# Attention stage of a macaron block: part copies two slots later, the last batch's zeros behind the layer norm's factors, the low part of the maxima ahead of the fourth batch's combination

## The chip, the core and the metric

The kernel runs on one core of a Trainium2 chip. The metric is the device time of one execution in microseconds (us), median of three runs. The engines are TensorE (PE; its weight loads are PEld), VectorE (DVE), ScalarE (ACT), GpSimd (POOL) and SyncE (SP, which only issues transfers here; its queue is SPq, and ACTq is ScalarE's queue of transfers). Each has its own list of instructions, and they wait for each other by semaphores.

## The reference

Eight sequences of 256 tokens with 128 features pass three sublayers:

```python
x = x + 0.5 * ffn(layernorm(x))         # 8 experts of width 352, top 2 of a softmax router
x = x + attention(layernorm(x))         # 16 heads of 8 features, rotary positions, ALiBi bias
x = x + 0.5 * ffn(layernorm(x))
```

with, for each token, `ffn = sum_k w_k * ((gelu(x W1_e) * (x V1_e)) W2_e) + bias` over its two experts e, and attention as softmax(q k^T * scale + bias) v, followed by a projection.

## The kernel before

The first feed-forward stage (to about 163 us) and the last one (from about 361 us) go over blocks of 128 tokens sorted by expert. Between them lies the attention stage, where all edits are. It runs batch by batch, b = 0 to 7, and each batch has 16 slots, s = 0 to 15. The order of every engine is written out by hand: a loop over b and s, with a list of conditions such as `if s == 8 and b >= 1`, in which each engine does its own share of the same slot. All engines take their list in order, and a wait holds what stands behind it.

What the engines do in slot s of batch b:

- TensorE computes the scores of batch b a second time, transposed and with the maxima's rows in them (`scores_2`, one per slot, lines 1704 and 1683), beside the first scores of batch b+1 (`scores_1`, line 1674), from which the maxima come. It also does the weighted values (line 1717, slots 5, 9, 13 and slot 1 of the next batch), the transposes, the values, queries and keys of batch b+2 and the projection of batch b-1 (line 1741, slot 8).
- ScalarE does the exponential of slot s (`attention_exp`, line 937), into a ring of three banks, and copies: `part(b + 2, 0)` and `part(b + 2, 1)` (line 919) round queries and keys of batch b+2 to their first and second bf16 level, `aT_copy` (line 948) is what the projection needs, `oT_copy` (line 944) what the output's transposes need, `ln2(b - 1)` (line 796) applies the second layer norm to batch b-1 in slot 10, and `ln_at` the attention's layer norm to a later batch. `max_high` (line 925) rounds the transposed maxima, and `max_row` (line 930) sends a row of them, high or low, from ScalarE's own queue; the next batch's second scores wait for both rows.
- VectorE finds the maxima (`row_max`, line 1333), rotates (`rotate_cos`, `rotate_sin`, lines 1319 and 1325), takes the low part of the maxima (`max_low`, line 1338), normalizes (lines 1342 and 1351), adds the projection (line 1357), computes statistics (lines 1028 and 1031), and adds a later batch's gathered expert rows (`combine`, line 1310).
- GpSimd does for each batch `split_qk` in three steps (lines 577, 580, 583): it sums the two rotated terms, then subtracts the first level, then the second. Step 1 waits for `part(.., 0)` and step 2 for `part(.., 1)`. Behind the three steps stand, in its list, `number_pairs(b - 1)` (line 563) and `rstd_of(2, b - 1, ..)`, the factors of the second layer norm (lines 532 to 537), for which `ln2` on ScalarE waits, and then scatters of rows (line 547). In batch 7 there are no parts to split; there `zero_scatter(1)` (lines 590 and 594) writes the zero rows that fill up the last stage's expert blocks.
- SyncE loads a batch's gathered rows (`grow`, 256 KB, lines 510 and 516), sends bias rows (`bias_row`, lines 474 to 487), and stacks the levels (`stack`, line 500, twelve transfers for a batch: six of level 0, four of level 1, two of level 2). The last stage's expert blocks are loaded at line 426, once the zeros and the scattered rows have landed.

Of the kernel before, what the change touches and what calls it, by code (L numbers as in the profile page):

```python
# [14 lines left out]
B, N, D = 8, 256, 128  # L15
# [110 lines left out]
def macaron(nc, x, small_w, w1, v1, w2, ffn_bias, proj_b, slopes, ident, dist, dist_t, rope, expert_ids,  # L126
            far, ones_rows, out):
    ctx = ExitStack()
    with ctx:
# [238 lines left out]
        def _(sp):  # L368
# [120 lines left out]
            def pairs(r, b):  # L489
                return yp[r][b * 2 * N:(b + 1) * 2 * N, :].rearrange("(k t p) d -> p k t d", k=2, p=P)  # L490
# [17 lines left out]
            for b in range(B):  # L508
                if b == 0:
                    sp.dma_start(grow, pairs(0, 2)).then_inc(g_landed, 16)  # L510
                    sp.wait_ge(rows_landed[1], 16 * 13)
                    for j in range(13):
                        bias_row(2, j)
                if b + 3 < B:
                    sp.wait_ge(comb[0], 4 * (b + 1))
                    sp.dma_start(grow, pairs(0, b + 3)).then_inc(g_landed, 16)
                if b + 2 < B:
                    stack(b + 2)
            blocks(1)
# [7 lines left out]
        def _(pool):  # L527
# [207 lines left out]
            for b in range(B):  # L735
                if b + 2 < B:
                    project_bias(b + 2)
                if b >= 2:
                    scatter2(b - 2, [2 * b - 4])
                if b == B - 1:  # L740
                    pool.wait_ge(s2_full, 16 * b + 7)
                    scatter2(b - 2, [2 * b - 3])
                    pool.wait_ge(s2_full, 16 * b + 12)
                    zero_scatter(1)
                if b + 2 < B:
                    for step in range(3):
                        if b == 0 and step == 2:
                            rstd_of(1, 3, 6, TB)
                        split_qk(b + 2, step)
                if b >= 1:  # L750
                    number_pairs(b - 1)
                    rstd_of(2, b - 1, 2 * b - 2, TB)
                if 2 <= b < B - 1:
                    scatter2(b - 2, [2 * b - 3])
                if b >= 1 and b + 3 < B:
                    rstd_of(1, b + 3, 2 * b + 6, TB)
                if b == B - 2:

                    pool.wait_ge(s2_full, 16 * (B - 2))
                    nc.gpsimd.memset(zero_rows2, 0.0).then_inc(zmem, 1)  # L760
                    pool.wait_ge(zmem, 7)
                    nc.gpsimd.iota(zero_rows2[:, :, D].bitcast(U32), [[1, ZG + 1]], base=SCRAP, channel_multiplier=ZR
                                   ).then_inc(numbered, 1)
                if b == B - 1:

                    pool.wait_ge(s2_full, 16 * (B - 1))
                    nc.gpsimd.iota(run[2][:, 0, :], [[REG, E]], base=0, channel_multiplier=0,
                                   allow_small_or_imprecise_dtypes=True).then_inc(numbered, 1)
                if b >= 1:
                    copy_again(b - 1)  # L770
# [18 lines left out]
        def _(act):  # L789
# [196 lines left out]
            for b in range(B):  # L986
                for s in range(16):
                    attention_exp(b, s)
                    if s == shift(b) and b + 2 < B:
                        xT_copy(1, b + 2, xT, psA[:, 0:N])  # L990
                    if s == (1 + shift(b) if b else 13) and b + 2 < B:
                        values(b + 2)
                    if s == 2 and b >= 1:
                        oT_copy(b - 1, 1)
                    if s == 7 and b == 0:
                        ln_at(2)
                    if s == (6 if b else 11) and b + 2 < B:
                        part(b + 2, 0)
                    if s == 7 and b >= 1:
                        aT_copy(b - 1)  # L1000
                    if s == (8 if b else 12) and b + 2 < B:
                        part(b + 2, 1)
                    if s == 15 and b == 0:
                        ln_at(3)
                    if s == 10:
                        oT_copy(b, 0)
                        if b >= 1:
                            ln2(b - 1)
                    if s == (max_slot(b) if b else 11) and b + 1 < B:
                        max_high(b + 1)  # L1010
                        max_row(b + 1, 0)
                        max_row(b + 1, 1)
                    if s == 13 and b >= 1:
                        xT_copy(2, b - 1, xT, psD[:, 0:N])
                    if s == 15 and b >= 1 and b + 3 < B:
                        ln_at(b + 3)
# [7 lines left out]
        def _(dve):  # L1024
# [399 lines left out]
            for b in range(B):  # L1424
                for s in range(16):
# [26 lines left out]
                        combine(0, 2)  # L1452
                    if s == 4 and b == 0:
                        combined_stats(2)
                    if s == (9 if b else 11) and b + 3 < B:
                        combine(0, b + 3)
                    if s == 11 and b >= 1:
                        normalize(b, 0)
                    if s == max_slot(b) and b + 1 < B:
                        max_low(b + 1)  # L1460
                    if s == 12 and b == 0:
                        normalize(b, 0)
                    if s == 12 and b + 3 < B:
                        combined_stats(b + 3)
# [393 lines left out]
```

## Time and profile before

| | before |
|---|---|
| median of 3 runs | 482.89 us (482.72 to 483.32) |
| profiled execution | 485.12 us, its span 483.3 us |
| mean granted TensorE clock | 0.958 |
| PE busy | 415.7 us, 86% |
| DVE busy | 303.8 us, 63% |
| POOL busy | 242.4 us, 50% |
| ACT busy | 234.7 us, 49% |

The span is what the profiler saw between the first and the last instruction; some 2 us lie around it. The busy shares are averages over three stages; the attention stage fills the stretch from 164 to 361 us, about 25 us for each batch.

### The profile page before, as it was taken

How to read it: one execution, taken by the hardware profiler on the slowest of the kernel's cores; microseconds unless marked ns; L12 is line 12 of the kernel's file. 1: busy time of each engine (PE TensorE's matmuls, PEld its weight loads, DVE VectorE, ACT ScalarE, POOL GpSimd, SP SyncE). 2: the span in 40 equal slices, each digit the busy share in tenths (PEclk: the TensorE clock that was granted, in tenths of full speed). 3: DMA queues.
4: the chain of work that ended last, by engine and by line, in shares of the span. 5: the costliest groups of instructions: out<-in, count | busy, mean ns of one | idle time of the engine just before them, and what ended most of it. 6: DMA issues, size and time to landing. Idle time of an engine off the chain costs nothing.

```text
span 483.3 us, 11942 instructions
## 1 busy us (share of the span) xinstructions
PE 415.7 (86%) x3959; PEld 353.0 (73%) x3959; DVE 303.8 (63%) x909; ACT 234.7 (49%) x568; POOL 242.4 (50%) x342
## 2 busy tenths in 40 slices
PE   1999996999999797889797889888858999999890
PEld 0888885989999664667575667666538999989880
DVE  3777978455677582776677586756615575544662
ACT  3744551544534555453656556555544544444441
POOL 7567788556543333232726254524330766684441
PEclk9999999899999997998999899999887999999997
DMA  8971121334442233020303111210021123324422
GB/s 233 298 109 50 52 73 38 79 78 114 96 102 65 58 73 90 17 72 14 96 19 81 32 44 48 54 39 15 23 82 35 56 78 84 104 69 115 142 75 79
DMA packets 52640, 37.21 MB, mean 77 GB/s; under 512 B 5890, under 2 KB 49634, under 8 KB 52450
## 3 DMA queue, kind: packets, MB, share of 16 engines
q1 hardware_dynamic: 47142, 25.52, 22.1%
q0 software_dynamic: 4784, 10.54, 6.5%
q8 instruction: 34, 0.56, 0.5%
q10 hardware_dynamic: 656, 0.40, 0.4%
q14 instruction: 24, 0.20, 0.1%
HBM read 14.98 MB, written 12.96 MB: 58 GB/s over the span
## 4 chain that ended last, share of the span: by engine, by line
PE 40%; DVE 9%; issue 8%; ACT 6%; DMA 6%; POOL 5%; SPq 3%; ACTq 2%; POOLq 0%; DVEq 0%
PE bank L1571 6%; PE bank L1717 4%; PE bank L1553 3%; DVE nm L1333 3%; PE bank L1564 3%; PE bank L1555 3%; PE bank L1554 3%; PE bank L1674 3%; PE bank L1683 3%; PE bank L1704 3%; POOL yp L554 3%; ACT stage L937 2%; DMA qk_rows<-wd 2%; ACTq L930 2%; DMA yp<-scr,dest 2%
## 5 line engine op out<-in xcount | busy, mean ns | idle before, releaser
L554 POOL DMA_INDIRECT yp<-scr,dest x77 | 75.2, 977 | 88.5 <-ACT scr L830 77.6
L1333 DVE TENSOR_REDUCE nm<-bank 128x2 f32<-128x512 f32 x128 | 83.7, 684 | 31.7 <-PE bank L1683 31.0
L937 ACT ACTIVATE stage<-bank 128x512 f32<-128x512 f32 x128 | 73.5, 596 | 57.2 <-PE bank L1683 52.6
L1209 DVE TENSOR_TENSOR scr<-bank,scr 128x352 f32<-128x352 f32 x77 | 44.0, 571 | 49.2 <-ACT scr L843 48.4
L1683 PE MATMUL bank<-near_slopes,near_ints 96*128 96x64 bf16 x1024 | 74.1, 195 | 0.0
L1683 PEld LDWEIGHTS bank<-near_slopes,near_ints 96*128 96x128 bf16 x1024 | 67.2, 99 | 7.9
L1571 PE MATMUL bank<-wd,scr 128*128 (+1 forms) x462 | 64.9, 277 | 1.3 <-ACT scr L823 1.3
L1553 PE MATMUL bank<-wu,xbT 128*128 x154 | 57.9, 376 | 6.8 <-DVE scr L1209 4.1
L823 ACT ACTIVATE scr<-bank 96x128 f32<-96x128 f32 x77 | 21.0, 273 | 84.6 <-DVE scr L1192 83.2
L1571 PEld LDWEIGHTS bank<-wd,scr 128*128 128x128 f32 (+1 forms) x462 | 58.0, 192 | 1.9 <-issue 1.7
L1704 PE MATMUL bank<-qk_rows 128*128 128x256 bf16 x256 | 50.7, 284 | 6.2 <-DMA qk_rows<-wd 3.0
L1674 PE MATMUL bank<-qk_rows 126*128 126x256 bf16 x256 | 49.5, 279 | 6.4 <-DVE nm L1333 4.6
L1555 PE MATMUL bank<-wu,xbT 128*128 x154 | 50.9, 330 | 0.0
L1554 PE MATMUL bank<-wu,xbT 128*128 x154 | 50.7, 329 | 0.0
L843 ACT ACTIVATE scr<-bank 128x352 f32<-128x352 f32 x77 | 35.7, 464 | 20.1 <-PE bank L1555 15.7
L1717 PE MATMUL bank<-stage,vaug 128*9 128x256 f32 x512 | 37.6, 416 | 4.0 <-ACT stage L937 3.8
L1564 PE MATMUL bank<-idn,scr 128*128 128x128 f32 (+1 forms) x231 | 38.7, 277 | 2.3 <-ACT scr L830 2.1
L1553 PEld LDWEIGHTS bank<-wu,xbT 128*128 128x128 f32 x154 | 30.0, 195 | 8.3 <-issue 8.1
L547 POOL DMA_INDIRECT xs<-qk_rows,pos x28 | 28.9, 1031 | 10.6 <-issue 10.3
L1704 PEld LDWEIGHTS bank<-qk_rows 128*128 128x128 bf16 x256 | 20.6, 101 | 18.0 <-issue 6.7
L1564 PEld LDWEIGHTS bank<-idn,scr 128*128 128x128 f32 (+1 forms) x231 | 28.4, 138 | 6.4 <-issue 4.9
L1192 DVE COPY scr<-bank 128x256 f32<-128x256 f32 x77 | 31.9, 414 | 1.3 <-PE bank L1564 1.2
(225 smaller groups left out, 803.0 us busy)
## 6 DMA issues: line engine op xcount, KB each, us to landing
qk_rows<-lev SPq DMA_DIRECT2D x96, 64.0 KB
scr<-xs SPq DMA_DIRECT2D x77, 64.5 KB, 1.8
stage<-yp SPq DMA_DIRECT2D x8, 256.0 KB, 3.3
scr<-yp SPq DMA_DIRECT2D x6, 256.0 KB, 3.3
stage<-in_w SPq DMA_DIRECT2D x8, 176.0 KB, 4.8
stage<-in_v SPq DMA_DIRECT2D x8, 176.0 KB, 5.4
xs<-qk_rows SPq DMA_DIRECT2D x3, 451.5 KB, 11.7
yp<-scr,dest POOLq DMA_INDIRECT x77
```

Of the source, the lines that this page charges most:

```text
L554: nc.gpsimd.indirect_dma_start(out=yp[PHASE[n]][:, :], out_offset=bass.IndirectOffsetOnAxis(ap=dest[:, n:n + 1], axis=0), in_=ysb[:, n % Y ...
L937: nc.scalar.activation(probs[:, g % RING, kt, 2 * (hp % 2):2 * (hp % 2) + 2, :], psS2[(b * 16 + j) % 3][:, :].rearrange("p (h n) -> p h n" ...
L1333: nc.vector.tensor_reduce(nm[:, qt, 2 * hp:2 * hp + 2], psS1[i % 2][:, :].rearrange("p (h n) -> p h n", h=2), AX.X, ALU.max, negate=True). ...
L1553: nc.tensor.matmul(dst, hi, moving(n, a), start=True, stop=False)
L1554: nc.tensor.matmul(dst, lo, moving(n, a), start=False, stop=False)
L1555: nc.tensor.matmul(dst, hi, moving(n, a + 2 * F), start=False, stop=True).then_inc(done, 1)
L1564: i = nc.tensor.transpose(ph[n % len(ph)][0:w, k * P:(k + 1) * P], hid[:, n % 2, f:f + w], idn[:, :])
L1571: i = nc.tensor.matmul(ph[n % len(ph)][:, 3 * P:4 * P], hTs[0:w, n % 2, k * P:(k + 1) * P], wd[0:w, bass.ds(experts[n], 1), k, :].rearrang ...
L1674: nc.tensor.matmul(o[:, j * N:(j + 1) * N], qs[b % RING][0:S1_ROWS, h, qt * P:(qt + 1) * P], ks[b % RING][0:S1_ROWS, h, :], start=(j == 0) ...
L1683: i = nc.tensor.matmul(o[:, :, at:at + LW], near_ints[:, x, a, :], near_slopes[:, 2 * hp:2 * hp + 2, :], start=False, stop=(a == LQ - 1))
L1704: nc.tensor.matmul(o[:, a * N:(a + 1) * N], ks[b % RING][0:S2_ROWS, h, kt * P:(kt + 1) * P], qs[b % RING][0:S2_ROWS, h, :], start=(a == 0) ...
L1717: m = nc.tensor.matmul(psO[j * VW:j * VW + HD + 1, (g % 2) * N:(g % 2 + 1) * N], vaug[:, b % RING, kt, 4 * g + j, :], probs[:, (4 * b + g) ...
```

## The change

On ScalarE, `part(b + 2, 0)` goes from slot 6 to slot 8 and `part(b + 2, 1)` from slot 8 to slot 10, for batches 1 to 5. On GpSimd, in batch 7, `zero_scatter(1)` and its wait go from ahead of the numbering and the factors to behind them, and the wait for slot 11's second scores (`s2_full`) is dropped. In batch 0 the load of batch 3's rows goes ahead of the bias rows of the third ring buffer on SyncE, `combine(0, 3)` goes from slot 11 to slot 12, behind `max_low(1)`, on VectorE, and `max_row(1, 1)` goes from slot 11 to slot 12, behind the exponential of that slot, on ScalarE.

```diff
@@ SyncE
             for b in range(B):
                 if b == 0:
                     sp.dma_start(grow, pairs(0, 2)).then_inc(g_landed, 16)
+                if b + 3 < B:
+                    sp.wait_ge(comb[0], 4 * (b + 1))
+                    sp.dma_start(grow, pairs(0, b + 3)).then_inc(g_landed, 16)
+                if b == 0:
                     sp.wait_ge(rows_landed[1], 16 * 13)
                     for j in range(13):
                         bias_row(2, j)
-                if b + 3 < B:
-                    sp.wait_ge(comb[0], 4 * (b + 1))
-                    sp.dma_start(grow, pairs(0, b + 3)).then_inc(g_landed, 16)
                 if b + 2 < B:
                     stack(b + 2)
@@ GpSimd
                 if b == B - 1:
                     pool.wait_ge(s2_full, 16 * b + 7)
                     scatter2(b - 2, [2 * b - 3])
-                    pool.wait_ge(s2_full, 16 * b + 12)
-                    zero_scatter(1)
...
                 if b >= 1:
                     number_pairs(b - 1)
                     rstd_of(2, b - 1, 2 * b - 2, TB)
+                if b == B - 1:
+                    zero_scatter(1)
@@ ScalarE
                     attention_exp(b, s)
+                    if s == 12 and b == 0:
+                        max_row(1, 1)
...
-                    if s == (6 if b else 11) and b + 2 < B:
+                    if s == (8 if b else 11) and b + 2 < B:
                         part(b + 2, 0)
                     if s == 7 and b >= 1:
                         aT_copy(b - 1)
-                    if s == (8 if b else 12) and b + 2 < B:
+                    if s == (10 if b else 12) and b + 2 < B:
                         part(b + 2, 1)
...
                         max_high(b + 1)
                         max_row(b + 1, 0)
-                        max_row(b + 1, 1)
+                        if b:
+                            max_row(b + 1, 1)
@@ VectorE
-                    if s == (9 if b else 11) and b + 3 < B:
+                    if s == 9 and b >= 1 and b + 3 < B:
                         combine(0, b + 3)
                     if s == 11 and b >= 1:
                         normalize(b, 0)
                     if s == max_slot(b) and b + 1 < B:
                         max_low(b + 1)
                     if s == 12 and b == 0:
+                        combine(0, b + 3)
                         normalize(b, 0)
```

## Rows read from the trace of the kernel before

**Rows 1.** The page, its first part: busy us of each engine, share of the span.

```profile
PE 415.7 (86%) x3959; PEld 353.0 (73%) x3959; DVE 303.8 (63%) x909; ACT 234.7 (49%) x568; POOL 242.4 (50%) x342
```

**Rows 2.** The waits: who waited for whom, us in total, times, longest.

```profile
ACT lev L919 <- POOL scr L577: 15.7, 6, 3.9
...
ACT stage L937 <- DVE wd L1338: 4.1, 2, 2.9
```

**Rows 3.** Timeline of SyncE, batch 0: start us, us, line, transfer.

```profile
177.72 0.73 SPq L516 DMA_DIRECT2D scr<-yp  x1
180.51 8.18 SPq L500 DMA_DIRECT2D qk_rows<-lev  x12
```

**Rows 4.** Timeline of batch 0; idle before it and its releaser stand in brackets.

```profile
169.07 1.14 DVE L1310 SCALAR_TENSOR_TENSOR xres<-scr,wts,xres 128x128 f32<-128x128 f32 x4 [0.67 <-DMA scr<-yp]
...
180.93 1.73 DVE L1310 SCALAR_TENSOR_TENSOR xres<-scr,wts,xres 128x128 f32<-128x128 f32 x4 [1.20 <-DMA scr<-yp]
...
182.69 0.42 DVE L1338 TENSOR_TENSOR wd<-bank,wd 16x256 bf16<-16x256 f32 x1
...
183.75 0.60 ACT L937 ACTIVATE stage<-bank 128x512 f32<-128x512 f32 x1 [2.87 <-DVE wd L1338]
...
186.46 0.90 ACT L796 ACTIVATE scr<-xres,nmr,rstd 128x128 f32<-128x128 f32 x2
```

**Rows 5.** Timeline of batch 2, slots 8 to 13, all engines.

```profile
229.25 2.59 DVE L1333 TENSOR_REDUCE nm<-bank 128x2 f32<-128x512 f32 x4
...
230.66 0.63 ACT L919 ACTIVATE lev<-scr 128x512 bf16<-128x512 f32 x1 [2.80 <-POOL scr L577]
...
232.10 0.71 PE L1741 MATMUL bank<-wsm,scr 128*128 128x128 f32 x4 [0.99 <-ACT scr L948]
...
232.55 0.63 ACT L919 ACTIVATE lev<-scr 128x512 bf16<-128x512 f32 x1
...
233.26 1.16 POOL L583 TENSOR_TENSOR lev<-scr,lev 128x512 bf16<-128x512 f32 x1 [0.74 <-ACT lev L919]
...
235.28 0.60 ACT L937 ACTIVATE stage<-bank 128x512 f32<-128x512 f32 x1 [1.50 <-PE bank L1683]
...
236.12 0.20 POOL L537 TENSOR_TENSOR nmr<-nmr,rstd 128x2 f32<-128x2 f32 x1
...
236.34 0.88 ACT L796 ACTIVATE xn<-xres,nmr,rstd 128x128 f32<-128x128 f32 x2
...
238.13 1.05 PE L1717 MATMUL bank<-stage,vaug 128*9 128x256 f32 x16
```

**Rows 6.** Chain that ended last: the maxima's rows of batches 2 and 4.

```profile
239.16 3.52 DMA qk_rows<-wd
...
290.68 2.52 DMA qk_rows<-wd
```

**Rows 7.** Timeline of batch 7 and the start of the last stage.

```profile
349.53 0.30 DVE L1031 BATCH_NORM_AGGREGATE mv<-bst 128x2 f32<-128x6 f32 x2
...
351.01 0.97 POOL L590 DMA_INDIRECT xs<-qk_rows,zpos  x1 [1.93 <-PE bank L1683]
...
355.30 0.88 ACT L796 ACTIVATE xn<-xres,nmr,rstd 128x128 f32<-128x128 f32 x2 [3.79 <-POOL nmr L537]
...
357.40 14.91 SPq L426 DMA_DIRECT2D scr<-xs  x10
...
362.76 0.52 PE L1543 MATMUL bank<-idn,scr 128*128 128x128 f32 x3 [0.38 <-issue]
```

**Rows 8.** Timeline of ScalarE in batch 1, exponential 10.

```profile
207.80 0.60 ACT L937 ACTIVATE stage<-bank 128x512 f32<-128x512 f32 x1 [2.58 <-PE bank L1683]
```

**Rows 9.** Windows: stretch, its us, busy of PE PEld DVE ACT POOL, PEclk, DMA share, GB/s.

```profile
203.00:207.00 4.00, 3.97 (x38) 2.65 (x38) 2.86 (x9) 1.69 (x3) 2.96 (x7) 0.57 0.36 94
...
222.00:243.00 21.00, 17.15 (x235) 13.21 (x233) 16.24 (x46) 12.06 (x25) 9.91 (x18) 1.00 0.24 65
...
270.00:275.00 5.00, 5.00 (x59) 3.60 (x57) 2.47 (x7) 2.02 (x4) 2.06 (x2) 0.83 0.05 16
```

## The prediction

> **What bounds the kernel now.** I read the page first. Over the whole span TensorE is busy 86% and VectorE 63% [rows 1], so the question is not which engine is full but which wait ends last where the edits are. All four edits lie in the attention stage, from about 164 to 361 us. The waits by engine come next [rows 2]: ScalarE stood still 15.7 us in six places for the GpSimd addition of line 577, and 4.1 us in two places for the low part of the maxima (line 1338). Then I followed the timeline of batch 0 [rows 3, 4], one steady batch (batch 2, rows 5; batches 3, 4 and 5 repeat it within 0.1 us in these steps), and batch 7 [rows 7]. The chain of waits runs through the same steps, and ends each batch at the transfer of the maxima's rows [rows 6]. In short, in a steady batch the order is: VectorE's row maxima and rotation, the GpSimd addition, ScalarE's part copy, an exponential, TensorE, and at the batch's end the maxima's rows. ScalarE, GpSimd and VectorE take their instructions in the written order, so an instruction that waits holds everything behind it.
>
> **Part copies two slots later (batches 1 to 5).** In batch 2 ScalarE stood still 2.80 us before the first part copy at 230.66, because line 577 was not done. Behind it stood the exponential of slot 7 and the copy that the projection needs, and TensorE's projection started 0.99 us late, at 232.10 instead of 231.11 [rows 5]. With the part copy behind exponential 8, the exponentials of slots 7 and 8 and the copy for the projection lie before it, and the first part copy still starts at about 230.66, since GpSimd isn't earlier. VectorE is no help to more: its four row maxima run to 229.25 + 2.59 = 231.84 [rows 5]. So the projection and all behind it come 0.99 us earlier. That is the gain.
>
> The price is in the second part copy. It goes from behind exponential 8 to behind exponential 10. Exponential 10 started at 235.28 [rows 5]; 0.99 earlier is 234.29, and ScalarE's next instruction follows 0.5 us later, so the second copy starts at about 234.8, where it started at 232.55. GpSimd's last subtraction (line 583) waits for it, and queued behind that on GpSimd are the numbering and the four operations of the layer norm's factors of batch b-1 (lines 532 to 537). ScalarE waits for these factors in slot 10 too, with two applications of the layer norm (line 796), which stand right behind the second part copy and the output copy. Before: second copy starts 232.55, line 583 at 233.26, line 537 ends at 236.12 + 0.20 = 236.32, line 796 starts at 236.34 [rows 5]. So from the start of the second copy to line 796 there are 236.34 - 232.55 = 3.79 us, of which nothing showed, because exponentials 9 and 10 and the output copy lay in them. After: 234.8 + 3.79 = 238.59. Only the output copy (0.6 us) lies in it now. ScalarE stands still some 2.6 us there, in place of the 2.80 us in slot 6, and everything behind line 796 (exponentials 11 and 12, the maxima's high part, both row transfers) starts 238.59 - 236.34 = 2.25 us later than before. The weighted values of slot 13, which started at 238.13 [rows 5], need exponential 11. The wait moved from a place where TensorE lost 0.99 us to one where it loses it all.
>
> Batches 4 and 5: +2.25 each. In batch 2 the maxima's rows took 3.52 us (batch 3 likewise), against 2.52 in batch 4 [rows 6]; SyncE issued a 256 KB load of gathered rows beside them there, and in batch 4 none. With the rows 2.25 us later that load is mostly done. The gain lies between 0 and the 1.0 us of difference; I take 0.8, nearer the full difference since the load keeps its place: +1.45 each. SyncE's stacking transfers of the later two levels go out some 2.3 us later, and land some 2 us before the next batch's first scores; I cost them at nothing, 0 to +1 in all if that cover is thin.
>
> Batch 1: the longest ScalarE stall, 3.9 us [rows 2], was the same copy, and the projection gains about 1.0 too. But there ScalarE waited 2.58 us for TensorE before exponential 10 at 207.80 [rows 8], while TensorE ran near half its clock: granted 0.57 of full speed (1.2 of 2.4 GHz for most of it) from 203 to 207 [rows 9]. So ScalarE has slack there. If the slow stretch stays, the second copy starts at 207.80 + 0.5 - 0.99 = 207.3 and line 796 at 207.3 + 3.79 = 211.1, which is 2.3 late; an estimated 1.5 of it is slack, and 0.8 is lost. If the earlier projection keeps the clock up, TensorE's work ahead of exponential 10 shortens by up to 1.7 us (below), line 796 starts near 209.5, and the batch keeps its gain. Bounds -1.0 to +0.8, value -0.5, since the idle that precedes the slow stretch is what shrinks.
>
> **Batch 0: rows of batch 3 loaded ahead of the bias rows, low part ahead of the combination.** SyncE issued the load of batch 3's gathered rows only at 177.72, behind thirteen bias-row transfers, and the combination in VectorE stood 1.20 us for it until 180.93 [rows 3, 4]. Behind the combination (1.73 us) came the low part at 182.69, and only then could ScalarE, which had been held 2.87 us at the low part's row transfer, do exponential 12 at 183.75 [rows 4]. After: the load goes out as soon as the first combination ends, 169.07 + 1.14 = 170.2 [rows 4], ten microseconds before its use, and ScalarE does exponential 12 at about 181.5, 2.3 us earlier. The transfer of the low part is issued 1.0 us earlier, and VectorE no longer stands 1.20 us. What is late next: the layer norm of batch 3. Its statistics follow the combination; with the low part (0.42) moved ahead, and 1.20 us of idle less that wait for the high part which comes first now (some 0.4), they come 0.6 to 0.8 us earlier, GpSimd's factors likewise, and line 796 at 186.46 [rows 4], which stood behind the delayed exponentials and not the factors, becomes about 185.6. So -0.9; bounds -2.3 (exponential 12's whole shift) and -0.5.
>
> On SyncE the thirteen bias rows start at 170.7 instead of 165.9, so they end near 182.5, and the twelve stacking transfers (8.18 us, from 180.51 [rows 3]) run 182.6 to 190.8 and land near 193. They are wanted in slot 4 of batch 1, near 193.5 after the gain. Cover 0.5 us: cost 0, and +1.5 if a landing is slow.
>
> **Batch 7: zeros behind the factors.** ScalarE stood 3.79 us for the factors of batch 6 and started line 796 at 355.30; the zero scatters held GpSimd from 351.01 [rows 7]. The statistics are ready at 349.53 + 0.30 = 349.83, and the factors take 1.6 us, so they end near 351.5 and attention's end moves 3.7 us ahead. But the zeros now start behind the factors, near 352.0, about 1.0 us later. SyncE's first expert load came 357.40 - 351.01 = 6.39 us behind the first zero scatter [rows 7]: now 358.4, and with three loads landed TensorE's first transposes of the last stage can run at 361.3, where they ran at 362.76 [rows 7] behind attention's end. So the gain is 1.4, not 3.7. Bounds -3.5 (zeros don't gate) and 0.
>
> **The clock.** The granted clock fell to half after stretches in which TensorE idled: in 203 to 207 (0.57) behind the stall of batch 1, and in 270 to 275 (mean 0.83) behind the waits at the end of batch 3. In 222 to 243 it stayed full although TensorE was idle for 21 - 17.15 = 3.85 us in short gaps [rows 9]. Where TensorE is busy throughout, a slow stretch costs 4 x (1 - 0.57) = 1.7 us [rows 9]. After the change a gap of about 2.3 us stands before the weighted values of slot 13 in each of batches 2 to 5. A slow stretch behind it costs from nothing (where TensorE then waits for the maxima's rows anyhow) to 1.7 us. I take three such stretches at 0.9, less the one of batch 3 that was there (1.7): +1.0; bounds -1.7 to +5.1 (all four in full, less that one). The Trainium skill says in "TensorE: Matmul & The Clock Gate", section "What's actually happening", that the default state is throttled and activity releases the throttle. By that rule each of the four gaps would be paid for with a slow stretch, and the result would be that of the third rival; the rows from 222 to 243 show that short gaps alone need not be followed by one.
>
> **The sum.** -0.9 (batch 0) - 0.5 (batch 1) + 2 x 1.45 + 2 x 2.25 - 1.4 (batch 7) + 1.0 (clock) = +5.6 us. The profiled execution took 485.12 us for a span of 483.3, 2.2 over the median of 482.89; differences inside the span carry over, so 482.9 + 5.6 = 488.5 us.
>
> **Rivals.** (1) Faster: the new wait does not bind. It decides on whether the 3.79 us chain behind the second part copy ends before ScalarE has other work done; that needs exponential 10 and the output copy to cover it, or the factors not to stand behind line 583. Then each steady batch gains 0.4 (the output copy, delayed by the part copy) to 0.99: -0.9 - 0.5 - 4 x 0.4 - 1.4 = -4.4, 478.5 us; 476 with the full 0.99. Against it stands the order in which line 583 and line 537 follow each other in rows 5, with 3.1 us from one to the end of the other, and ScalarE starting 0.02 us behind it. (2) Middle: the ends gain more than I take (batch 0 -2.3, batch 7 -3.0, batch 1 -1.0, clock 0): -2.3 - 1.0 + 7.4 - 3.0 = +1.1, 484.0 us. (3) Every gap is followed by half clock and it falls on the start of the next batch: 4 x 1.7 on the +4.6 of the sum without its clock term: +11.4, 494.3 us. (4) The stacking transfers of batch 2 land late and batch 1 pays: +1.5 on the forecast, within its own width.
>
> **How the numbers follow.** Forecast with rival 4 (486 to 492 us): 0.66. Rival 1: 0.11. Rival 2 (483.5 to 486): 0.10. Rival 3 (over 492): 0.13. Faster by more than 0.2%, about what a measurement of this kernel can tell from no change: 0.12. Within 0.2% (481.9 to 483.9): 0.05. Slower: 0.83. The range takes in rival 2 and most of rival 3 and leaves out rival 1 and the tail above 494: 484.0 to 494.0.
>
> **What would show it.** Right: in batches 2 to 5 ScalarE's stall for line 577 is gone or under 0.5 us, and a new one of 2 to 3 us stands before line 796 with line 537 as what ended it, four times; line 583 starts 2.2 us later against the projection; the combination of batch 3 has no wait for its load; line 796 of batch 6 has no stall, and TensorE waits a few microseconds for its first expert rows. Wrong: line 796 follows the output copy at once in the steady batches (rival 1), or granted clock near 0.5 after each slot 13 (rival 3), or VectorE waiting in slot 4 of batch 1 for longer than before (rival 4).

## The result, and the profile after

The changed kernel takes 488.62 us, median of 10 runs, where before took 482.79 us in the same comparison: ratio 1.0135, 95% interval 1.0105 to 1.0166. It is slower by 5.8 us, and 488.5 had been forecast. The ratios leave out runs over 1.5% above their kernel's fastest, and the medians are of all runs, so the two can differ by up to 0.6%. Its profiled execution took 486.47 us for a span of 484.7, only 1.4 us over that of before. The two profiles differ by less than the medians for a reason outside the change: from 80 to 90 us, in the first feed-forward stage, the granted TensorE clock was 0.83 before and 1.00 after, and the attention stage began 2.6 us earlier after (first exponential at 161.7 instead of 164.3 us). So I compare stretches that begin at the first exponential.

The windows of before, then of after; columns as in [rows 9].

```profile
80.00:90.00 10.00, 7.07 (x42) 6.93 (x43) 6.80 (x22) 2.78 (x8) 6.89 (x13) 0.83 0.21 44
165.00:325.00 160.00, 136.56 (x1793) 102.53 (x1789) 110.84 (x303) 86.28 (x175) 62.19 (x103) 0.95 0.20 54
```

```profile
80.00:90.00 10.00, 6.91 (x47) 5.69 (x47) 3.35 (x9) 4.07 (x14) 7.27 (x13) 1.00 0.30 60
165.00:325.00 160.00, 134.31 (x1710) 101.38 (x1707) 105.65 (x290) 83.49 (x168) 60.07 (x100) 0.90 0.19 51
```

In the 160 us of the attention stage TensorE got 0.90 of full speed instead of 0.95: 31 us at half clock in place of 17. The first part of the page and the waits of after show where it stood still (lines are 1 higher on ScalarE and GpSimd, 4 higher on VectorE, 5 higher on TensorE than before):

```profile
PE 414.9 (86%) x3959; PEld 352.1 (73%) x3959; DVE 300.9 (62%) x909; ACT 235.0 (48%) x568; POOL 243.2 (50%) x342
...
DVE wd L1342 <- ACT wd L926: 18.7, 8, 3.6
...
POOL lev L584 <- ACT lev L920: 13.9, 5, 2.8
ACT xn L797 <- POOL nmr L538: 13.5, 5, 2.7
...
PE bank L1722 <- ACT stage L938: 11.4, 6, 2.5
...
PE bank L1548 <- DMA scr<-xs: 8.1, 4, 3.8
...
ACT lev L920 <- POOL scr L578: 3.7, 6, 0.6
```

ScalarE's wait for the first addition fell from the 15.7 us of [rows 2] to 3.7, and in its place it waits 13.5 us, in five places of up to 2.7, for the layer norm's factors. The 4.1 us for the low part are 2.5. TensorE's weighted values waited 3.8 us for exponentials in one place before; they wait 11.4 in six places now.

The same place as [rows 5], batch 2 of after, timeline of all engines:

```profile
224.97 0.63 ACT L920 ACTIVATE lev<-scr 128x512 bf16<-128x512 f32 x1 [0.63 <-POOL scr L578]
225.25 0.69 PE L1746 MATMUL bank<-wsm,scr 128*128 128x128 f32 x4
...
228.42 0.60 ACT L938 ACTIVATE stage<-bank 128x512 f32<-128x512 f32 x1 [1.51 <-PE bank L1688]
228.91 0.62 ACT L920 ACTIVATE lev<-scr 128x512 bf16<-128x512 f32 x1
...
229.61 1.16 POOL L584 TENSOR_TENSOR lev<-scr,lev 128x512 bf16<-128x512 f32 x1 [2.77 <-ACT lev L920]
...
232.46 0.20 POOL L538 TENSOR_TENSOR nmr<-nmr,rstd 128x2 f32<-128x2 f32 x1
232.69 0.88 ACT L797 ACTIVATE xn<-xres,nmr,rstd 128x128 f32<-128x128 f32 x2 [2.67 <-POOL nmr L538]
...
234.10 1.48 PE L1722 MATMUL bank<-stage,vaug 128*9 128x256 f32 x16 [2.48 <-ACT stage L938]
```

The projection (line 1746) has no wait in front of it: the 0.99 us are gained. The first part copy keeps a wait of 0.6 us, a little over the 0.5 that the prediction allowed. From the second part copy (228.91) to the layer norm (232.69) there are 3.78 us, where before had 3.79, but ScalarE now has only its output copy to do in them and stands still 2.67 us. The weighted values behind it start 2.48 us late, and run at a lower clock (1.48 us instead of 1.05).

Batch 0, ScalarE's and VectorE's timeline of after, to be held against [rows 4]:

```profile
178.59 0.42 DVE L1342 TENSOR_TENSOR wd<-bank,wd 16x256 bf16<-16x256 f32 x1 [1.19 <-ACT wd L926]
179.04 1.29 DVE L1314 SCALAR_TENSOR_TENSOR xres<-scr,wts,xres 128x128 f32<-128x128 f32 x4
...
179.22 0.60 ACT L938 ACTIVATE stage<-bank 128x512 f32<-128x512 f32 x1 [0.66 <-ACT wd L926]
...
183.29 0.88 ACT L797 ACTIVATE scr<-xres,nmr,rstd 128x128 f32<-128x128 f32 x2 [1.00 <-POOL nmr L538]
```

The combination has no wait for its load, and ScalarE's 2.87 us are 0.66. What is late next is the layer norm, as forecast. From the first exponential it starts 183.29 - 161.7 = 21.6 us on; before it was 186.46 - 164.3 = 22.2. VectorE's idle 1.19 us stayed: it waits now for the high part instead of the load, where the forecast had some 0.4.

Batch 7 and the start of the last stage, all engines, against [rows 7]:

```profile
355.53 0.88 ACT L797 ACTIVATE xn<-xres,nmr,rstd 128x128 f32<-128x128 f32 x2
355.96 1.09 POOL L591 DMA_INDIRECT xs<-qk_rows,zpos  x1 [0.53 <-issue]
...
361.57 8.19 SPq L426 DMA_DIRECT2D scr<-xs  x9
...
364.86 0.87 PE L1548 MATMUL bank<-idn,scr 128*128 128x128 f32 x3 [3.77 <-DMA scr<-xs]
```

The 3.79 us before the layer norm are gone, and TensorE gives them back: it stands 3.77 us for the first expert rows, which can't be loaded before the zeros have landed.

The times by step, from one profiled execution each. A step runs from one projection's start (line 1741 before) to the next; the first begins at the first exponential, the last ends at the last stage's first transposes (line 1543):

| step | before | after | difference | forecast |
|---|---|---|---|---|
| first exponential to projection in batch 1 | 38.72 | 37.08 | -1.6 | -1.9 |
| batch 1 to 2 | 29.07 | 26.45 | -2.6 | -0.5 |
| batch 2 to 3 | 24.84 | 26.25 | +1.4 | +1.45 |
| batch 3 to 4 | 26.62 | 27.84 | +1.2 | +1.45, less clock |
| batch 4 to 5 | 24.07 | 27.58 | +3.5 | +2.25, plus clock |
| batch 5 to 6 | 21.13 | 25.77 | +4.6 | +3.25, plus clock |
| batch 6 to 7 | 19.16 | 19.12 | 0.0 | 0 |
| batch 7 to the last stage | 14.84 | 13.05 | -1.8 | -1.4 |
| sum | 198.4 | 203.1 | +4.7 | +5.6 |

(The forecast of a batch is from layer norm to layer norm; from projection to projection the 0.99 us appear once, as a gain in the first step and as a loss from batch 5 to 6.)

One profile of before is a weak base for the first two rows. Two kernels below (batch 7's edit alone, and the zeros early in the kernel before) are the same as before up to batch 7. They took 66.3 and 66.0 us for the first two steps together, where this profile of before took 67.8; from batch 6 to 7 they took 20.3 and 19.2. In the four steps from batch 2 to 6 they took 96.5 us both, before 96.7. A second profile of the changed kernel has 64.2 us in the first two steps and 107.6 in the four, this one 63.5 and 107.4.

### The profile page after: what moved, and what is told of

It is laid out like the page before. It is cut to its first block, busy times and chain, and to the rows that moved or that the text cites. A ratio compares the mean times of both kernels' runs of the same rounds, so it can differ in the third digit from the quotient of the medians.

```text
span 484.7 us, 11942 instructions
## 1 busy us (share of the span) xinstructions
PE 414.9 (86%) x3959; PEld 352.1 (73%) x3959; DVE 300.9 (62%) x909; ACT 235.0 (48%) x568; POOL 243.2 (50%) x342
## 4 chain that ended last, share of the span: by engine, by line
PE 32%; POOL 12%; issue 12%; DVE 10%; DMA 6%; ACT 4%; ACTq 1%; SPq 1%; POOLq 0%; DVEq 0%
POOL yp L555 6%; DVE nm L1337 5%; PE bank L1722 4%; PE bank L1576 4%; PE bank L1679 3%; PE bank L1688 3%; PE bank L1709 3%; PE bank L1558 2%; PE bank L1569 2%; PE bank L1560 2%; PE bank L1559 2%; DVE scr L1329 2%; DMA scr<-xs 2%; DMA yp<-scr,dest 2%; ACT stage L938 1%
## 5 line engine op out<-in xcount | busy, mean ns | idle before, releaser
L1688 PE MATMUL bank<-near_slopes,near_ints 96*128 96x64 bf16 x1024 | 75.4, 197 | 0.0
L1688 PEld LDWEIGHTS bank<-near_slopes,near_ints 96*128 96x128 bf16 x1024 | 68.6, 101 | 8.7
L1213 DVE TENSOR_TENSOR scr<-bank,scr 128x352 f32<-128x352 f32 x77 | 40.2, 522 | 48.3 <-ACT scr L844 46.6
L1709 PE MATMUL bank<-qk_rows 128*128 128x256 bf16 x256 | 52.5, 292 | 2.9 <-DMA qk_rows<-wd 2.4
L1722 PE MATMUL bank<-stage,vaug 128*9 128x256 f32 x512 | 37.1, 411 | 11.6 <-ACT stage L938 11.4
L1569 PE MATMUL bank<-idn,scr 128*128 128x128 f32 (+1 forms) x231 | 38.1, 274 | 2.2 <-ACT scr L831 1.8
L548 POOL DMA_INDIRECT xs<-qk_rows,pos x28 | 29.2, 1042 | 10.3 <-issue 10.0
```

The lines of the kernel that those rows point to most:

```text
L1569: i = nc.tensor.transpose(ph[n % len(ph)][0:w, k * P:(k + 1) * P], hid[:, n % 2, f:f + w], idn[:, :])
L1688: i = nc.tensor.matmul(o[:, :, at:at + LW], near_ints[:, x, a, :], near_slopes[:, 2 * hp:2 * hp + 2, :], start=False, stop=(a == LQ - 1))
L1709: nc.tensor.matmul(o[:, a * N:(a + 1) * N], ks[b % RING][0:S2_ROWS, h, kt * P:(kt + 1) * P], qs[b % RING][0:S2_ROWS, h, :], start=(a == 0) ...
L1722: m = nc.tensor.matmul(psO[j * VW:j * VW + HD + 1, (g % 2) * N:(g % 2 + 1) * N], vaug[:, b % RING, kt, 4 * g + j, :], probs[:, (4 * b + g) ...
```

## The experiments

Each was compared with the kernel before on the same chip, five rounds. The medians of before moved between 481.0 and 482.4 us from chip to chip (482.8 in the comparison above), so the ratios count.

**The part copies alone.**

```diff
@@ the kernel before, ScalarE
-                    if s == (6 if b else 11) and b + 2 < B:
+                    if s == (8 if b else 11) and b + 2 < B:
                         part(b + 2, 0)
...
-                    if s == (8 if b else 12) and b + 2 < B:
+                    if s == (10 if b else 12) and b + 2 < B:
                         part(b + 2, 1)
```

> The kernel before with nothing changed but the two part copies (slots 8 and 10 in batches 1 to 5). Theory (the second copy holds GpSimd's last subtraction and the layer norm's factors behind it, and ScalarE stalls for them): all of the loss and none of the two gains, 5.6 + 0.9 + 1.4 = +7.9 us on before, about 490.7 us; ScalarE stands 2 to 3 us before the layer norm of slot 10 in five batches. Rival (the loss is made in batch 0 or batch 7, or by slow stretches of the clock behind them): within 2 us of before or faster.

Measured: 489.51 us, ratio 1.0242 (1.0191 to 1.0293), against 480.96 of before there. The forecast was +7.9 us. So the loss, 8.6 us between the medians and 9 to 14 by the interval of the ratio, is all in the copies. From batch 2's projection to batch 6's the profile has 107.7 us, as much as the changed kernel. The waits of this kernel:

```profile
ACT xn L796 <- POOL nmr L537: 17.3, 6, 3.8
...
POOL lev L583 <- ACT lev L919: 13.9, 5, 2.8
...
ACT lev L919 <- POOL scr L577: 3.7, 6, 0.6
```

Five of the six waits before line 796 are the new ones; the one of 3.8 is batch 7's, which this kernel still has.

**The part copies undone.**

```diff
@@ the changed kernel, ScalarE
-                    if s == (8 if b else 11) and b + 2 < B:
+                    if s == (6 if b else 11) and b + 2 < B:
                         part(b + 2, 0)
...
-                    if s == (10 if b else 12) and b + 2 < B:
+                    if s == (8 if b else 12) and b + 2 < B:
                         part(b + 2, 1)
```

> The changed kernel with both part copies back in slots 6 and 8, so batch 0's and batch 7's edits alone. Theory: -0.9 - 1.4 = -2.3 us on before, about 480.5 us, and the stalls of 2.8 us for line 577's addition are back in slot 6. Rival (these edits cost): 488 us or more.

Measured: 479.45 us, ratio 1.0006 (0.9967 to 1.0044); the forecast ratio of 0.995 lies just outside. Batch 0's and batch 7's edits together cost nothing that can be measured, and gain less than 0.4%. In the profiled execution the stretch from the first exponential to the last stage took 194.9 us against 198.4; that is more than the twelve runs show, so single profiles are not to be read to the microsecond.

**The factors ahead of the last subtraction.** This takes away what the second copy holds, and leaves both copies where the change put them.

```diff
@@ the changed kernel, GpSimd
                     for step in range(3):
                         if b == 0 and step == 2:
                             rstd_of(1, 3, 6, TB)
+                        if step == 2 and b >= 1:
+                            number_pairs(b - 1)
+                            rstd_of(2, b - 1, 2 * b - 2, TB)
                         split_qk(b + 2, step)
-                if b >= 1:
+                if b + 2 >= B:
                     number_pairs(b - 1)
                     rstd_of(2, b - 1, 2 * b - 2, TB)
```

> The changed kernel, with the numbering and the layer norm's factors ahead of the last subtraction on GpSimd instead of behind it, batches 1 to 5; the copies stay in slots 8 and 10. Theory: the stall before the layer norm in slot 10 goes below 0.5 us, the projection keeps its 0.99 us, each of batches 2 to 5 gains 0.4 to 1.0 us on before, total 476 to 479 us. Rival (the copy in slot 10, or half clock behind shorter work, costs by itself): the stall goes but the time stays above 485 us.

Measured: 477.2 us, ratio 0.9942 (0.9899 to 0.9985). ScalarE's timeline, batch 2:

```profile
228.84 0.60 ACT L941 ACTIVATE stage<-bank 128x512 f32<-128x512 f32 x1 [1.50 <-PE bank L1691]
229.34 0.62 ACT L923 ACTIVATE lev<-scr 128x512 bf16<-128x512 f32 x1
229.86 0.59 ACT L948 ACTIVATE scr<-bank 128x512 f32<-128x512 f32 x1
230.34 0.87 ACT L800 ACTIVATE xn<-xres,nmr,rstd 128x128 f32<-128x128 f32 x2
```

The layer norm follows 1.00 us behind the second copy, with no wait, where the changed kernel had 3.78. One reordering on GpSimd turns a loss of 1.4% into a gain of 0.6%, with every copy in the place that looked costly. The copy's own time in slot 10 is not the cause. The total came out as forecast, but not by the steps that were forecast: batches 2 to 5 were to gain 0.4 to 1.0 us each, and the four steps from batch 2 to 6 took 97.7 us against 96.5 to 96.7 unedited. They hold 10.2 us of half clock where before has 3.4. The profile's gain lies in the other steps, 63.2 us in the first two against 66.0 and 66.3, and in the last two.

**The second copy one slot earlier.**

```diff
@@ the changed kernel, ScalarE
-                    if s == (10 if b else 12) and b + 2 < B:
+                    if s == (9 if b else 12) and b + 2 < B:
                         part(b + 2, 1)
```

> The changed kernel with the second part copy in slot 9 instead of slot 10, nothing else. Theory: the copy starts some 2 us earlier than in slot 10, so the chain of 3.8 us ends within 0.6 us of ScalarE's own arrival at the layer norm: stall under 1 us, time 479 to 482 us. Rival (as in the run before): above 485 us.

Measured: 477.62 us, ratio 0.9973 (0.9937 to 1.0009). The wait for the factors in this kernel's list:

```profile
ACT xn L797 <- POOL nmr L538: 5.9, 5, 1.2
```

1.2 us each instead of 2.7, and the loss is gone. I had expected under 1 us, and 479 to 482 us in all. So the price follows the length of the wait: the same two copies cost 8.6 us in slots 8 and 10 and nothing that can be measured in slots 8 and 9. The four steps from batch 2 to 6 took 97.9 us.

**The factors first in the kernel before.** The same edit on GpSimd as above, with the copies in slots 6 and 8.

```diff
@@ the kernel before, GpSimd
+                        if step == 2 and b >= 1:
+                            number_pairs(b - 1)
+                            rstd_of(2, b - 1, 2 * b - 2, TB)
                         split_qk(b + 2, step)
-                if b >= 1:
+                if b + 2 >= B:
```

> The kernel before with the numbering and the factors ahead of GpSimd's last subtraction in batches 1 to 5, the part copies left in slots 6 and 8. Theory (with the second copy in slot 8 the 3.8 us chain was covered, so its order is worth nothing): ratio 0.998 to 1.002. Rival (the order gains by itself): 0.994 as with the moved copies.

Measured: 483.48 us, ratio 1.0035 (1.0006 to 1.0065). The order gains nothing by itself; it was worth something only where the second copy is late. It costs a little, above the 1.002 that I gave it. With the second copy early, the factors now make GpSimd wait for VectorE's statistics, which come behind the projection, and the last subtraction stands behind them. GpSimd's timeline, batch 2 (the projection starts at 229.40):

```profile
231.40 0.24 POOL L532 TENSOR_SCALAR rstd<-mv 128x2 f32<-128x2 f32 x1 [1.40 <-DVE mv L1034]
...
233.02 1.26 POOL L583 TENSOR_TENSOR lev<-scr,lev 128x512 bf16<-128x512 f32 x1
```

The last subtraction starts 3.62 us behind the projection, where before had 233.26 - 232.10 = 1.16. That this is what costs is not shown: TensorE has no wait of over 0.2 us for the stacked rows in this profile.

**Batch 0's edits alone**, on the kernel before:

```diff
@@ SyncE
                     sp.dma_start(grow, pairs(0, 2)).then_inc(g_landed, 16)
+                if b + 3 < B:
+                    sp.wait_ge(comb[0], 4 * (b + 1))
+                    sp.dma_start(grow, pairs(0, b + 3)).then_inc(g_landed, 16)
...
@@ VectorE
                     if s == 12 and b == 0:
+                        combine(0, b + 3)
                         normalize(b, 0)
@@ ScalarE
                     attention_exp(b, s)
+                    if s == 12 and b == 0:
+                        max_row(1, 1)
```

> The kernel before with batch 0's edits alone (load ahead of the bias rows, low part ahead of the combination). Theory: 0.9 us less before the projection of batch 1, up to 2.3 with the clock kept up: 480.5 to 482 us against 482.8, ratio 0.995 to 0.999. Rival (the bias rows, issued 2 to 5 us later, make the first scores of batch 2 late, which eats the gain): ratio 1.000 or more and a longer wait in slot 4 of batch 1.

Measured: 482.15 us, ratio 1.0009 (0.9976 to 1.0042). The interval leaves out the 0.995 of the forecast and not its 0.999. The step to batch 1's projection took 37.31 us in the profile against 38.72 (38.3 and 38.1 in the two kernels that are unedited there), but the runs show no gain. The rival's wait for stacked rows isn't there either. The two halves were then run apart. **The load alone** (the SyncE edit above):

```diff
@@ SyncE
+                if b + 3 < B:
+                    sp.wait_ge(comb[0], 4 * (b + 1))
+                    sp.dma_start(grow, pairs(0, b + 3)).then_inc(g_landed, 16)
+                if b == 0:
                     sp.wait_ge(rows_landed[1], 16 * 13)
                     for j in range(13):
                         bias_row(2, j)
-                if b + 3 < B:
-                    sp.wait_ge(comb[0], 4 * (b + 1))
-                    sp.dma_start(grow, pairs(0, b + 3)).then_inc(g_landed, 16)
```

> The kernel before with SyncE's edit alone: batch 3's rows loaded ahead of the bias rows. Theory: VectorE's 1.20 us wait for the load goes, ScalarE's stall for the low part falls from 2.87 to about 1.7 us, step from the first exponential to batch 1's projection 0.5 to 1.2 us shorter. Rival (the later bias rows and stacking transfers cost as much in slot 4 of batch 1): a wait for the stacked rows there and no shorter step.

Measured: 480.76 us, ratio 0.9955 (0.9915 to 0.9994). Its timeline shows both that ScalarE's stall fell to 1.56 us and that the rival's wait is there:

```profile
180.72 0.60 ACT L938 ACTIVATE stage<-bank 128x512 f32<-128x512 f32 x1 [1.56 <-PE bank L1718]
...
191.23 0.39 PE L1675 MATMUL bank<-qk_rows 126*128 126x256 bf16 x2 [2.02 <-DMA qk_rows<-lev]
```

There is no half clock in this profile from the first exponential to 191 us, where before has it from 186 to 193. TensorE came to the first scores of batch 2 early and then stood 2.02 us for the stacked rows. The step was 38.31 us, 0.4 shorter than in the profile of before and no shorter than the 38.3 and 38.1 of the two unedited kernels. So both signs of the rival are there, although the ratio says a little faster. **The low part alone** (the other half):

```diff
@@ VectorE
                     if s == 12 and b == 0:
+                        combine(0, b + 3)
                         normalize(b, 0)
@@ ScalarE
                     attention_exp(b, s)
+                    if s == 12 and b == 0:
+                        max_row(1, 1)
```

> The kernel before with batch 0's order on VectorE and ScalarE alone (low part ahead of the combination, its row sent behind exponential 12), the load left behind the bias rows. Theory: ScalarE's stall for the low part goes below 0.3 us, but the combination still ends when its load allows, so the layer norm of batch 3 is late as before: step to batch 1's projection at most 0.7 us shorter. Rival (the exponential's 2.3 us come through): 1.5 us or more.

Measured: 481.7 us, ratio 1.0004 (0.9969 to 1.0040), with a step of 37.03 us. That is 1.7 shorter than in the profile of before, but 1.0 to 1.3 shorter than the two unedited kernels, between the 0.7 of the theory and the 1.5 of the rival. The runs show no gain. What batch 0's edits are worth one by one is left open: the intervals are -0.9% to -0.1% for the load and -0.3% to +0.4% for the low part, and both together -0.2% to +0.4%.

**Batch 7's edit alone**, on the kernel before:

```diff
@@ GpSimd
                     scatter2(b - 2, [2 * b - 3])
-                    pool.wait_ge(s2_full, 16 * b + 12)
-                    zero_scatter(1)
...
                     rstd_of(2, b - 1, 2 * b - 2, TB)
+                if b == B - 1:
+                    zero_scatter(1)
```

> The kernel before with batch 7's edit alone (zeros behind the factors). Theory: attention ends 3.7 us earlier, but the last stage's first expert rows land about 1 us later and TensorE stands 2 to 4 us for them: 1.4 to 1.9 us less, ratio 0.996 to 0.997. Rival A (the whole 3.7 us comes through): ratio 0.992. Rival B (later zeros cost more than the factors gain): above 1.000.

Measured: 480.0 us, ratio 0.9979 (0.9948 to 1.0011), with the step from batch 7 to the last stage at 13.00 us where before took 14.84. The forecast of 0.996 to 0.997 lies in the interval, and so does no change; Rival A's 0.992 does not. Its timeline has the wait for the rows:

```profile
358.28 0.88 PE L1543 MATMUL bank<-idn,scr 128*128 128x128 f32 x3 [3.73 <-DMA scr<-xs]
```

**The changed kernel again**, beside the last three on one chip:

> The changed kernel as it is, on the same chip as the three runs beside it. Theory: 5.6 us over before, ratio 1.0135 as measured, and between 0.5 and 1.1% under the kernel with the copies alone (1.0242 there). Rival (chips differ by as much as the edits of batches 0 and 7 are worth): ratio outside 1.010 to 1.017.

Measured: 489.2 us, ratio 1.0180 (1.0140 to 1.0220), a little above the expected 1.010 to 1.017, which was the sign of the rival that chips differ; its interval reaches down to 1.014. It is 0.6% under the copies alone, but that is between two chips, the intervals overlap, and the medians are 0.3 us apart. So a gain from the other edits is not shown by it. Between the medians the loss is 7.7 us here and was 5.8 above. The stretch from the first exponential took 204.2 us.

**The zeros early.** Zeros and factors both held the last stage back, one behind the other; here neither does.

```diff
@@ the kernel with the factors first, GpSimd
                 if b == B - 1:
+                    zero_scatter(1)
                     pool.wait_ge(s2_full, 16 * b + 7)
                     scatter2(b - 2, [2 * b - 3])
...
-                if b == B - 1:
-                    zero_scatter(1)
```

> The kernel with the factors first on GpSimd (run before, ratio 0.994), and batch 7's zero scatter moved ahead of the scatter that waits for slot 6, into GpSimd's idle time. Theory (in batch 7 only the zeros' landing holds the last stage back once the factors are early): TensorE's wait of 3.8 us for the first expert rows goes, a further 2 to 3.5 us, ratio 0.987 to 0.990, 474 to 476 us. Rival (the scattered token rows gate too, or GpSimd's scatter of slot 6 becomes late): wait stays, ratio 0.994.

Measured: 470.25 us, ratio 0.9766 (0.9701 to 0.9831), the fastest kernel of the study and better than both; 0.987 to 0.990 had been expected. The last stage's first transposes, then the windows of this kernel:

```profile
349.68 0.52 PE L1550 MATMUL bank<-idn,scr 128*128 128x128 f32 x3 [0.30 <-issue]
```

```profile
165.00:325.00 160.00, 136.18 (x1877) 104.26 (x1876) 114.08 (x310) 88.16 (x178) 63.51 (x106) 0.98 0.20 53
345.00:367.00 22.00, 19.70 (x171) 17.36 (x172) 11.61 (x48) 12.47 (x34) 6.34 (x12) 1.00 0.23 59
```

The wait for the rows is gone, and the step from batch 7 took 10.39 us instead of the 13.08 of the kernel it builds on: 2.7 us, as expected. The two profiled spans differ by 8.3 us (466.7 and 475.1). Another 3.5 us are in the last stage (117.0 us against 120.5), and 2.1 in batches 0 to 6; the edit touches neither. The same windows of the kernel with the factors first, with TensorE's gap of 3.8 us before that stage:

```profile
165.00:325.00 160.00, 138.51 (x1849) 105.17 (x1846) 112.68 (x306) 87.89 (x177) 62.25 (x103) 0.95 0.20 53
345.00:367.00 22.00, 16.27 (x130) 14.01 (x131) 8.65 (x38) 9.53 (x22) 3.12 (x6) 0.77 0.23 65
```

The clock is higher in both windows, and the first of them ends before anything that was moved. The six runs went from 466.5 to 473.9 us: three of them, the profiled one too, had a mean granted clock of 0.977 to 0.985 and at most 468.5 us, the other three 0.961 to 0.967 and 472.0 us or more. So the 2.7 us are shown, and the rest goes with the clock for a reason that these runs leave open.

**The zeros early in the kernel before**, to see whether that gain stands without the rest:

```diff
@@ the kernel before, GpSimd
                 if b == B - 1:
+                    zero_scatter(1)
                     pool.wait_ge(s2_full, 16 * b + 7)
                     scatter2(b - 2, [2 * b - 3])
-                    pool.wait_ge(s2_full, 16 * b + 12)
-                    zero_scatter(1)
```

> The kernel before with one edit: batch 7's zero scatter ahead of the scatter that waits for slot 6, its own wait for slot 11 dropped, so both the zeros and the factors are early. Theory (two things held the start of the last stage: the factors behind the zeros, and the zeros' landing): from batch 7's projection to the last stage's first transposes 10.3 to 11 us where before took 14.8 and the changed kernel 13.0, ratio 0.985 to 0.992. Rival (the large gain of the run before came from the clock alone): 13 us or more in that step, ratio above 0.995.

Measured: 476.29 us, ratio 0.9899 (0.9849 to 0.9949), with 9.58 us in that step, better than the expected 10.3:

```profile
353.29 0.52 PE L1542 MATMUL bank<-idn,scr 128*128 128x128 f32 x3 [0.31 <-issue]
```

The step is 5.3 us shorter than the 14.84 of before, and the ratio gives 4.9 us. A single call moved into GpSimd's idle time is worth 1.0% alone; the change's own move measured 0.2%, which can't be told from nothing.

## Why the prediction was right, point by point

- **The second copy's chain** carried the sign, and is shown: 3.79 us forecast from copy to layer norm, 3.78 measured; a stall of 2.6 forecast, 2.67 measured; gone with the factors first, and the loss with it.
- **The projection's 0.99 us**: as forecast; line 1746 has no wait in any of the five batches.
- **Steady batches**: +1.45 forecast and +1.4 measured from batch 2 to 3. The maxima's rows took 2.90 us there after the change (chain of waits) against the 3.52 of [rows 6], a relief of 0.6 where I took 0.8.
- **The clock term was the one mis-sized.** I had +1.0 us, three slow stretches at 0.9 less the one that was there. The windows of the changed kernel behind the late weighted values of batches 2 to 5:

```profile
235.00:238.00 3.00, 3.00 (x26) 2.18 (x18) 1.08 (x5) 1.84 (x4) 2.09 (x6) 0.50 0.38 115
262.00:268.00 6.00, 5.52 (x52) 4.40 (x54) 3.17 (x15) 4.21 (x9) 2.46 (x6) 0.50 0.09 30
290.00:296.00 6.00, 5.97 (x53) 4.63 (x55) 3.19 (x15) 4.22 (x9) 2.46 (x6) 0.50 0.06 18
317.00:323.00 6.00, 5.74 (x53) 4.70 (x53) 2.04 (x12) 3.05 (x6) 0.60 (x2) 0.50 0.05 14
```

  Each of the four gaps of 2.5 us was followed by half clock, all four as in rival 3. In the four steps from batch 2 to 6 half clock adds up to 23.9 us, in the second profile of this kernel and in the copies alone too; before has 3.4. These steps took 10.8 us more than before, where the waits had 8.4 in the sum and the clock 1.0. So the clock's part is 2.4 us by this reckoning, in place of 1.0. Batches 4 and 5 lost 1.3 and 1.4 us beyond the waits, batches 2 and 3 nothing: there TensorE had waited 1.11 and 1.31 us for the maxima's rows before, and has no such wait now. How much is the wait and how much the clock is reckoned and not measured, since the two came together in all three profiles with the long wait.
- **Batch 1**: -1.9 and -0.5 were forecast for the first two steps. Against the profile of before they gained 4.2 us, but that profile had a slow stretch at 203 to 207 us that the two kernels unedited there don't have. Against those two the changed kernel gained 1.8 to 2.8 in its two profiles, so 2.4 fits. The reasoning did not: the stretch at 203 to 207, on which it rested, belonged to one execution. Nor does the earlier projection keep the clock up: in the second profile half clock came again, from 211 to 215 us.
- **Batch 0**: the mechanism was right in the profile (layer norm 0.6 us earlier by the timeline, 0.9 forecast; the wait for the high part was taken at 0.4 us and is 1.19), but alone it isn't measurable.
- **Batch 7**: -1.4 forecast, -1.8 measured in the step; that later zeros would cap it is shown by both kernels with the zeros early.
- **Rival 1** fell with the stall. **Rival 2** fell with the ratio. **Rival 3**: its clock came, and so did its sign, granted clock near 0.5 after each slot 13; its price did not, 2.4 us in place of 6.8. **Rival 4**, late stacked rows in slot 4 of batch 1, did not show in the changed kernel, where half clock kept TensorE back. It showed in three kernels with the early load: 2.02 us with the load alone, 2.34 with the second copy in slot 9, 1.76 with the zeros early. So the cover of 0.5 us was thinner than costed.

That the total came within 0.2 us of the median is luck. On another chip the same two kernels differed by 7.7 us between the medians. In the profiles the steps up to batch 7 took 8.2 to 9.3 us more than in the two unedited kernels, where the sum had 7.0. The sign and the range rest on the wait before the layer norm, which is shown.

## What to carry to other kernels

Moving an instruction later frees what stands behind it, and delays what waits for it on other engines; follow that chain to the next instruction that the same engine waits for, and count what work still covers it. Here one copy moved by two slots lost its cover of 3.8 us, and moving the chain's other end in front was worth 2% against the change. When two things hold the same start (here factors and zeros on one queue), swapping them gains little; look for idle time before both.

## What the runs showed of the hardware that I had not expected

The last stage is the same code in all kernels. In the fourteen profiles it took 117.0 to 120.6 us, and that goes with half clock in its opening. Twelve of them have 3.4 to 8.0 us of half clock in the stage's first 30 us, and 118.9 us or more. Two have none, and both took 117.0: the zeros early, and the low part alone. A wait of 3.8 us right before the stage is not what decides it. All six profiles with that wait had half clock behind it (5.0 us or more), but so had the kernel before, where TensorE stood 0.38 us, and the zeros early in the kernel before, with 0.31; the low part alone stood 0.38 us and had none. The first 22 us of the stage in the low part alone, in the zeros early in the kernel before, and in before:

```profile
358.00:380.00 22.00, 20.65 (x157) 19.71 (x157) 13.59 (x52) 11.46 (x35) 9.99 (x15) 1.00 0.19 53
353.00:375.00 22.00, 20.43 (x142) 19.70 (x143) 12.46 (x46) 11.57 (x33) 8.78 (x14) 0.92 0.18 46
363.00:385.00 22.00, 20.64 (x136) 19.89 (x135) 11.36 (x39) 10.55 (x30) 8.34 (x14) 0.84 0.16 43
```

The clock also moves an unchanged kernel from run to run. Of 29 runs of the kernel before on one chip the five fastest took 476.0 to 477.7 us with a mean granted clock of 0.963 to 0.974, the five slowest 485.2 to 485.6 us with 0.946 to 0.957. A gain of 1 or 2 us is read from the step that the edit touches, and held against several profiles.
